# Layer 2 of a four-layer graph network: the state's node-major sum by DMA and POOL, its normalisation half a round later

### What is the reference?

```python
A = (adj != 0).astype(x.dtype)
h = x
for i in range(3):
    m = jnp.einsum('bnd,de->bne', h, weight[i])
    aggr = jnp.einsum('bst,bsd->btd', A, m)
    h = _gru_cell(aggr, h, w_ih, w_hh, b_ih, b_hh)
return h
...
x = _layernorm(x + _L0_gnn_ref(x, adj, L0_gnn_W, L0_gnn_a), axis=-1)
x = _layernorm(x + _L1_gnn_ref(x, adj, L1_gnn_weight, L1_gnn_w_ih, L1_gnn_w_hh, L1_gnn_b_ih, L1_gnn_b_hh), axis=-1)
```

### What was edited?

The sum products leave TensorE. The transposing DMA also runs for the last step's state, and POOL adds the two node-major halves into `HT`, which VectorE then reads. The norm step of a pair no longer starts with its first group in the second half of a round, but takes both groups within one round. In POOL's program `ln_rstd` of a pair stands behind the next pair's products and sums.

```diff
             def with_norm(j, u):
-                p = j - last - 1 + u
-                norm_step(p, p % 2, 1 - u, lambda k: 0 <= p - k < PAIRS)
+                p = j - last - 1
+                norm_step(p, p % 2, u, lambda k: 0 <= p - k < PAIRS)
...
         def state_transposes(eng):
-            for t in range((LAYERS - 1) * NG):
+            for t in range(LAYERS * NG):
...
-                if live(0):
-                    g = p * 2 + u
-                    eng.wait_ge(GR["hl"], at(g) + LAYERS * NG)
-                    eng.wait_ge(L1["y"], at(g, 1))
-                    for b in range(GB):
-                        mm(PS[:, 2, cols(b)], TP[:, g, 0, cols(b)], idh[:], start=True, stop=False)
-                        last = mm(PS[:, 2, cols(b)], TP[:, g, 1, cols(b)], idh[:], start=False, stop=True)
-                    last.then_inc(L1["sum"], 1)
...
-                    tt(HT[:, g, :], PS[:, 2, :], flat(X[:, g]), ALU.add).then_inc(L1["y"], 1)
+                    tt(HT[:, g, :], HT[:, g, :], flat(X[:, g]), ALU.add).then_inc(L1["y"], 1)
...
+            def gru_half(j, u):
+                t = j * 2 + u
+                g = (j % PAIRS) * 2 + u
+                eng.wait_ge(GR["n"], at(t))
+                eng.wait_ge(GR["h"], at(t, 2))
+                tt(WK[:, 10 + u, :], HT[:, g, :], WK[:, 6 + u, :], ALU.subtract).then_inc(GR["d"], 1)
+                eng.wait_ge(GR["d"], at(t))
+                eng.wait_ge(GR["z"], at(t))
+                tt(WK[:, 10 + u, :], WK[:, 10 + u, :], WK[:, 4 + u, :], ALU.mult).then_inc(GR["zd"], 1)
+
             def gru_round(j):
                 for u in range(2):
...
+                    gru_half(j, u)
+
+            def node_state(g):
+                done = (LAYERS - 1) * NG + g
+                eng.wait_ge(s_np[g // 2 % 2][g % 2], done // 4 * 16 + NP_READY + 16)
+                tt(HT[:, g, :], NP[:, g, 0, :], NP[:, g, 1, :], ALU.add).then_inc(L1["sum"], 1)
...
-            with eng.Fori(LAST_ROUND // 2, LAYERS * PAIRS // 2) as i:
-                for h in range(2):
-                    gru_round(i * 2 + (h - 1))
-                    ln_rstd(L1, i * 2 + (h - LAST_ROUND), h)
-            for h in range(2):
-                if h == 0:
-                    gru_round(LAYERS * PAIRS - 1)
-                ln_rstd(L1, PAIRS - 2 + h, h)
+            for t in range(2 * LAST_ROUND - 2, LAYERS * NG + 4):
+                if t < LAYERS * NG:
+                    gru_half(t // 2, t % 2)
+                g = t - (2 * LAST_ROUND - 2)
+                if g < NG:
+                    node_state(g)
+                p = g // 2 - 1
+                if g % 2 and 0 <= p < PAIRS:
+                    if p >= 2:
+                        eng.wait_ge(L1["norm"], at(p * 2 - 3))
+                    ln_rstd(L1, p, p % 2)
```

More of the change, by code:

```diff
@@ L368, in _ @@
             credit(eng, GR, "q rg zg hn gi")
-            credit(eng, L1, "sum tr")
+            credit(eng, L1, "tr")
             credit(eng, G2, "e wh pt pv tr")
@@ L1237, in _ @@
             credit(eng, GR, "d zd")
-            credit(eng, L1, "pw rstd shift")
+            credit(eng, L1, "sum pw rstd shift")
             credit(eng, G2, "pw rstd shift relu res")
```

### What did one profiled run look like?

One profiled execution on the slowest core, in us unless ns is written; L12 is line 12 of the kernel. 1 busy time (PEld: TensorE's weight loads), 2 busy tenths in 40 slices (PEclk: granted clock), 3 DMA queues, 4 the chain that ended last, 5 costly groups with the idle time before them and its releaser, 6 DMA issues.

```text
span 566.0 us, 10891 instructions
## 1 busy us (share of the span) xinstructions
PE 453.4 (80%) x3131; PEld 309.7 (55%) x3131; DVE 452.2 (80%) x1038; ACT 411.6 (73%) x974; POOL 326.8 (58%) x368
## 2 busy tenths in 40 slices
PE   2768998869989999999999888835998885566751
PEld 1645876754535555545555455423886675556651
DVE  2995798793688898888899898861579999889983
ACT  2893677774778887676666799877698888535885
POOL 1000179789646666666666676761076667756773
PEclk9986999997989999999999999965999999778987
DMA  9950003323333222233210000000000000001223
GB/s 226 294 131 1 1 16 62 64 51 66 68 65 65 56 56 57 56 64 66 56 38 2 1 1 1 1 2 0 1 2 1 1 2 1 1 0 38 76 87 104
DMA packets 79634, 26.58 MB, mean 47 GB/s; under 512 B 53472, under 2 KB 79584, under 8 KB 79584
## 3 DMA queue, kind: packets, MB, share of 16 engines
q1 hardware_dynamic: 78096, 25.25, 20.1%
q10 hardware_dynamic: 1488, 0.72, 0.5%
HBM read 9.18 MB, written 4.19 MB: 24 GB/s over the span
## 4 chain that ended last, share of the span: by engine, by line
PE 33%; DVE 25%; POOL 14%; issue 8%; ACT 8%; POOLq 0%; DVEq 0%; ACTq 0%
PE PS L353 32%; POOL ipow L1245 6%; DVE stats L923 4%; DVE X L949 3%; DVE WK L913 2%; ACT TP L651 2%; POOL WK L1285 2%; POOL WK L1282 2%; DVE WK L1078 2%; ACT WK L862 2%; DVE mdif L928 2%; DVE HT L1098 1%; DVE mdif L913 1%; DVE stats L1130 1%; POOL X L1258 1%
## 5 line engine op out<-in xcount | busy, mean ns | idle before, releaser
L353 PE MATMUL PS<-TP,HW 128*128 (+1 forms) x432 | 111.5, 386 | 12.3 <-DVE WK L913 11.2
L1245 POOL TENSOR_TENSOR ipow<-pvar,half 128x8 f32<-128x8 f32 x32 | 56.7, 1771 | 111.8 <-DVE pvar L913 111.7
L353 PE MATMUL PS<-WK,CW 128*128 128x512 f16 x432 | 110.0, 382 | 0.0
L1282 POOL TENSOR_TENSOR WK<-HT,WK 128x512 f32<-128x512 f32 x48 | 62.2, 1295 | 57.0 <-ACT WK L791 54.8
L651 ACT ACTIVATE WK<-PS 128x512 f32<-128x512 f32 (+1 forms) x128 | 70.6, 594 | 26.2 <-PE PS L353 14.3
L1285 POOL TENSOR_TENSOR WK<-WK 128x512 f32<-128x512 f32 x48 | 74.1, 1545 | 3.8
L1108 DVE TENSOR_TENSOR TP<-HT,TP (+1 forms) x48 | 57.2, 1193 | 18.9 <-ACT TP L651 17.6
L353 PEld LDWEIGHTS PS<-WK,CW 128*128 128x128 f16 (+1 forms) x432 | 42.7, 99 | 52.3 <-issue 2.4
L353 PEld LDWEIGHTS PS<-TP,HW 128*128 128x128 f16 x432 | 40.6, 99 | 53.3 <-DVE TP L1108 12.4
L363 PE MATMUL PS<-idf,X 128*128 128x128 f32 x256 | 45.8, 320 | 22.7 <-ACT X L838 11.2
L812 ACT ACTIVATE WK<-PS,brz 128x512 f32<-128x512 f32 x48 | 32.8, 684 | 33.1 <-PE PS L353 33.1
(11 more groups left out here) (125 smaller groups left out, 1045.1 us busy)
## 6 DMA issues: line engine op xcount, KB each, us to landing
WK<-in_adj_dram SPq DMA_DIRECT2D x16, 256.0 KB, 4.8
X<-in_x_dram SPq DMA_DIRECT2D x16, 256.0 KB, 5.6
out_dram<-WK SPq DMA_DIRECT2D x16, 256.0 KB, 2.3
NP<-TP SPq DMA_TRANSPOSE x48, 3.1
NP<-in_L_gnn_w_ih_dram ACTq DMA_DIRECT2D x1, 192.0 KB, 4.4
NP<-in_L_gnn_w_hh_dram ACTq DMA_DIRECT2D x1, 192.0 KB, 6.0
NP<-in_L_gnn_weight_dram ACTq DMA_DIRECT2D x1, 192.0 KB, 6.8
NP<-in_L_gnn_W_dram ACTq DMA_DIRECT2D x2, 64.0 KB, 3.0
```

The lines of the kernel that those rows point to most:

```text
L353: return eng.matmul(o, lhsT, rhs, start=start, stop=stop, skip_group_check=True)
L1245: tt(ipow[:, h, :], pvar[:, h, :], half[:], ALU.pow).then_inc(S["pw"], 1)
L1282: tt(WK[:, 10 + u, :], HT[:, g, :], WK[:, 6 + u, :], ALU.subtract).then_inc(GR["d"], 1)
```

### How fast was the old version?

| | |
|---|---|
| time, median of 3 runs | 569.67 us (567.18 to 569.84) |
| the profiled execution: time, span | 567.84 us, 566.0 us |
| mean granted TensorE clock | 0.929 |
| PE busy | 453.4 us (80%) |
| DVE busy | 452.2 us (80%) |
| ACT busy | 411.6 us (73%) |
| POOL busy | 326.8 us (58%) |
| sums (line 1127) begin | 298.8 to 382.1 us |

### Faster or slower?

Run time went up by 2.5%.

The changed kernel takes 584.45 us, median of 4 runs (582.12 to 585.1), beside 568.97 us for the kernel before in the same comparison: ratio 1.0253, 95% interval [1.0218, 1.0287], so 15.5 us slower between the medians. The profiled execution took 584.68 us, span 582.8, mean granted TensorE clock 0.907.

The account below looks back on a forecast made before the run. It took a ring through in-order engines, not TensorE, to bound the last eight recurrent rounds; with it cut, each engine's load remains. 569.7 - 5 (rounds) + 2 (drain) = 566.7 us; predicted 566.8, range 562 to 572.

Parts of the forecast that it names:

- a ring through POOL's power: Last eight recurrent rounds: in-order engines wait on each other, 11.55 to 12.0 us a turn; power behind next products cuts it.
- POOL's load: POOL's work per touched round with the two sums: 10.7 us, some 11.1 with issue gaps.
- VectorE is busy 10.6 us in a round: VectorE's load in a 12.0 us round; rounds expected at 11.2 us, giving back about 5 us over seven.
- The strongest way to the other side: POOL and VectorE slow each other; rounds stay at 12 us, drain costs 3 us: 572.7 us; chance of slower 0.20.
- The drain costs 2 us: After the last rounds: pair 6's normalisation lands on ScalarE just before pair 7's, about 2 us more.

### Why was the prediction wrong?

The main cause, shown: POOL's wide operations hold those of VectorE that read two operands from SBUF, and the change raised that holding (the time by which they last longer than the shortest of their kind) from 3.5 to 23.9 us in the last rounds of layer 2. VectorE had become their bound, so it came out as time: the rounds that the change touches (from the 33rd of layer 2's 48 new states to the last) took 12.5 us more, and the drain before the next layer 3.3 more. With all wide POOL work of those rounds cut to 8 columns, and order, DMA and operands kept, the changed kernel took 564.92 us instead of 584.45, and VectorE's holding was down to 0.2 us. With only y (VectorE's addition of the residual) reading PSUM in place of the sum in SBUF, and all of POOL's work kept, it took 577.21. That POOL simply had too much work is not the cause: from 299 to 385 us nothing of POOL's stood in the chain of waits.

Point by point:

- *The rounds were bound by a ring through POOL's power and not by TensorE; putting the power behind the next products cuts it.* Right about the ring. The wait before the eight powers fell from 23.5 us to 0.5, and with the sums left on TensorE the new order made the touched rounds 0.8 us shorter, although the holding rose from 3.5 to 9.5 us; by these figures the order is worth some 7 us without the holding (an estimate). That a round holds far less TensorE work is not what the profile shows: from 300 to 370 us TensorE was busy 60.4 us (the ends of its matmuls are modelled), VectorE 61.9. Only its place outside the ring spoke for it.
- *POOL's load becomes some 10.7 us a round, 11.1 with gaps.* About right: the sum took 1.29 us where 1.2 was put in. POOL still had slack; from 300 to 425 us its differences waited 18.8 us for ScalarE's tanh, 3.3 before.
- *VectorE is busy 10.6 us in a round, so rounds will be 11.2 us and give back 5.* This is the step that failed. The 10.6 was the load of a schedule in which POOL stood idle during VectorE's small steps (the operations on 8 columns behind the statistics, 0.17 us each) and y read PSUM; it was carried over as if an operation's length were its own. In the changed kernel VectorE was busy 37.1 of 40 us in four stretches between 310 and 380 us, and rounds took about 14, so 13.2 us of each. In place of the 5 us given back, the touched rounds took 12.5 us more.
- *The strongest way to the other side: POOL and VectorE slow each other, rounds stay at 12 us, and the time is 572.7 us.* The right mechanism, sized at 3 us where the loss was 15.5. What a held operation costs was in the profile before the change: the low half (the difference that makes the state's second f16 half) had a mean of 856 ns beside a shortest of 691, and the longest new state 1744 ns beside a median of 684. A held operation waits out the rest of the POOL operation, up to some 1.2 us, however short it is itself.
- *The drain costs 2 us.* It cost 3.3. The parts were as described: a last DMA (3.75 us of waiting), the sum (1.15), and pair 6's normalisation ahead of pair 7's, 3.08 us on ScalarE.

The holding fits what the Trainium skill states on its page "SBUF — State Buffer", sections "Who interferes with whom" and "Summary: rules for kernel authors": a VectorE instruction with both inputs in SBUF contends with GpSimd's reads, one with at most one SBUF input outside the two-port modes does not, and whichever issues second is blocked until the first ends. The trace agrees for POOL's wide operations: small steps ended at 340.21, 341.55 and 342.66 us, the POOL operations beside them at 340.18, 341.52 and 342.64, and y took 682 ns with PSUM as its operand against 995 with SBUF. It does not agree for POOL's power on 8 columns, beside which the low half kept its 0.69 us; there the measurement decides.

Two parts of the loss do not add. Taking y's operand from PSUM while POOL kept its sums made the kernel 7.2 us faster, though y itself had been held only 5.0 us in all; cutting the sums to 8 columns made it 9.5 us faster (574.9 us). Together that would be 16.8, and with the sums back on TensorE, which does both, it was 10.4 (574.03 us). A held operation shifts the following ones into POOL's next operation.

The TensorE clock had a small share. In three of the slices of 10 us between 310 and 380 us its granted clock was 0.83 to 0.88 in the mean, with TensorE busy 56 to 65% of them, where the kernel before kept 1.00 from 300 to 370. Once it stood in the chain: no matmul ran from 372 to 374 us, the granted clock was 0.50 (1.2 GHz) from 376 to 379, and 12 matmuls took 4.45 us, beside 6 in 1.46 at the full clock, some 1.5 us more. The kernel with the sums back on TensorE had slices of 0.84 and 0.83 as well, and its touched rounds were 13.3 us shorter.

The order alone is not the culprit: with POOL's sums and the old order the kernel took 603.78 us, because the sum then stood in the ring and rounds took 17.4 us. What stays open is why the drain varies from 19.9 to 22.2 us among kernels of the new order; with the sums on TensorE it was the longest.

### What carries over to other kernels?

Before work is moved to POOL, list VectorE's operations with two SBUF operands that can run beside it: each can grow by up to the length of a POOL operation, and short steps lose most, so price them with POOL's duration, not their own. If VectorE is near full, leave an operand in PSUM, or keep the small steps where POOL waits for them anyway. An idle POOL that looks like waste may be what keeps VectorE short.

### What did the runs show of the hardware?

- A step on 8 columns took 1.22 us beside a POOL operation on 512 columns, and 0.17 alone.
- POOL's power on 8 columns did not hold VectorE, though it lasts 2.02 us and reads SBUF: in the kernel before, the low half began within it seven times, once at 343.94 us, and took 0.69 us each time. With POOL's wide operations cut to 8 columns the low half began 0.09 us into the power (336.53 beside 336.44 us) and took 0.69 us again. The holding goes with POOL's wide operations, not with POOL being busy.
- The holding goes both ways. A product of POOL's on 512 columns took 1.60 us where it began during VectorE's low half (364.68 us) and 1.28 where nothing held it, and the power took 2.02 us begun during VectorE's new state (342.72 us) and 1.64 in the drain.
- The transposing DMAs beside the last rounds, 16 more of them, lengthened no VectorE operation: with POOL's work narrowed and the DMAs kept, y took 681 ns.
